# Six experts' weights instead of three are rounded to bf16 in DRAM, two of the 18 pieces behind the slot table's request

## The edit

`CASTED` names six experts in place of three, so 18 pieces are rounded in DRAM in place of nine, and 27 pieces in place of 36 are loaded as f32. Sixteen of the 18 are requested in units 6 to 30, the last two behind the request of the slot table and ahead of the first gather of rows. The bf16 copies are read by SyncE's requests, as before.

```diff
-CASTED = (4, 7, 10)
-CAST_UNITS = range(7, 24, 2)
+CASTED = (4, 6, 8, 10, 12, 14)
+CAST_UNITS = (6, 8, 9, 11, 12, 14, 15, 17, 18, 20, 21, 23, 25, 27, 29, 30)
...
                         g_.wait_ge(s_tb, 16 * 2 * NT)
                         g_.wait_ge(s_pe, MS("t:wo15_1"))
                         g_.dma_start(tabS[:].rearrange("p a c -> p (a c)"),
                                      tab_d[0:NTAB, :].rearrange("(p a) c -> p (a c)", p=128)).then_inc(s_tab, 16)
+                        to_bf16(len(pieces) - 2)
+                        to_bf16(len(pieces) - 1)
```

## What the kernel has to compute

```python
x = x + rwkv(layernorm(x))                 # x: (8, 2048, 1024)
# rwkv: time mix, k, v, r = three 1024x1024 products, the WKV scan, sigmoid(r) * wkv, a 1024x1024 product
h = layernorm(x)
probs = softmax(h @ router_w + router_bias)              # 16 experts
top_w, top_i = top_k(probs, 2)                           # 2 per token, normed
routed = combine[:, 15:16] * h                           # the 16th expert passes h on
for e in range(15):
    y = (silu(h @ gate_w[e]) * (h @ up_w[e])) @ down_w[e]   # 1024 -> 512 -> 1024
    routed = routed + combine[:, e:e+1] * y
shared = (silu(conv3(h)) * (h @ shared_up_w)) @ shared_down_w
x = x + shared + routed
```

## The kernel as it stood

| what | before |
|---|---|
| median of 3 runs | 815.18 us (814.55 to 817.24) |
| the profiled execution | 812.57 us, span 810.9 us on the slowest core |
| spans of the 8 cores | 792.5 to 810.9 us |
| TensorE busy | 660.3 us, 81% |
| VectorE busy | 416.0 us, 51% |
| ScalarE busy | 307.2 us, 38% |
| software DMA queue | 88.93 MB, 67.2% of 16 engines' span |
| main hardware DMA queue | 39.01 MB, 15.5% |
| largest links of the chain that ended last | the adds of expert rows to the output, "DMA out<-ysb,idxS", 18%; TensorE in all 41% |
| f32 weight pieces loaded | 36, 1024 KB each as written, 28.0 us from request to landing |
| pieces rounded in DRAM | 9, 1024 KB each, 9.8 us |
| bf16 pieces loaded | 9, 1024 KB each, 13.9 us |

### Profiler output for the unedited kernel

How to read it: one execution, slowest core, us unless ns; L and a number is a source line. 1 busy time by engine, 2 the same in 40 slices (tenths; PEclk the granted TensorE clock), 3 DMA queues, 4 the chain that set the end, 5 groups by cost and what they waited for, 6 DMA issues and landing times.

```text
span 810.9 us, 12049 instructions; the slowest of 8 cores (792.5 to 810.9 us)
## 1 busy us (share of the span) xinstructions
PE 660.3 (81%) x3784; PEld 332.0 (41%) x3784; DVE 416.0 (51%) x749; ACT 307.2 (38%) x573; POOL 209.8 (26%) x253
## 2 busy tenths in 40 slices
PE   1687599779777985989999669959995799999892
PEld 1242244335332432444446335524552454545451
DVE  6899979989798886735332112312232122212231
ACT  6672487968482376420012112312221122212021
POOL 1010000000061007044314124413343163432224
PEclk9999799979998997889999979988997899999897
DMA  8988477765659933999499999999999799999976
GB/s 208 160 201 145 78 162 179 174 163 109 139 147 208 192 67 67 172 165 173 143 203 204 248 187 171 168 246 167 179 192 213 169 148 181 188 170 160 196 121 102
DMA packets 32549, 135.13 MB, mean 167 GB/s; under 512 B 6949, under 2 KB 7077, under 8 KB 24672
## 3 DMA queue, kind: packets, MB, share of 16 engines
q0 software_dynamic: 19776, 88.93, 67.2%
q1 hardware_dynamic: 10112, 39.01, 15.5%
q10 hardware_dynamic: 2592, 6.36, 2.1%
HBM read 162.39 MB, written 48.12 MB: 260 GB/s over the span
## 4 chain that ended last, share of the span: by engine, by line
PE 41%; DMA 23%; DVE 15%; issue 10%; ACT 7%; POOL 2%; another core or an unknown queue 1%; DVEq 0%; POOLq 0%; ACTq 0%; SPq 0%
DMA out<-ysb,idxS 18%; PE ps L486 8%; PE ps L405 7%; PE ps L441 6%; PE ps L570 5%; PE ps L495 5%; PE ps L515 4%; DMA out<-ysb 3%; PE ps L512 3%; DVE EV L687 2%; DVE PQ L681 2%; DVE mix L647 2%; PE ps L538 2%; DVE mix L655 1%; POOL out L1192 1%
## 5 line engine op out<-in xcount | busy, mean ns | idle before, releaser
L405 PE MATMUL ps<-mix,wqkv 128*128 128x512 bf16 x768 | 185.0, 399 | 33.4 <-DVE mix L655 24.6
L405 PEld LDWEIGHTS ps<-mix,wqkv 128*128 128x128 bf16 x768 | 76.2, 102 | 131.4 <-issue 55.4
L1042 ACT ACTIVATE sg<-ps 128x320 f32<-128x320 f32 (+1 forms) x76 | 35.2, 469 | 203.2 <-PE ps L495 107.6
L570 PE MATMUL ps<-wt,hE 128*128 128x512 bf16 (+1 forms) x360 | 91.6, 389 | 11.7 <-ACT ysb L1057 7.4
L1192 POOL DMA_INDIRECT out<-ysb,idxS x45 | 69.6, 1546 | 120.1 <-DVE hE L789 55.0
L495 PE MATMUL ps<-xgT,wt 128*128 128x320 bf16 x480 | 79.6, 311 | 21.6 <-ACT sg L1042 21.4
L834 DVE TENSOR_SCALAR ysb<-ps,tabS 128x512 f32<-128x512 f32 (+1 forms) x45 | 33.7, 748 | 117.0 <-PE ps L570 54.0
L515 PE MATMUL ps<-xgT,wt 128*128 128x320 bf16 x480 | 76.9, 304 | 0.0
L789 DVE TENSOR_TENSOR hE<-sg,ps 128x320 bf16<-128x320 f32 x60 | 29.0, 488 | 87.0 <-PE ps L515 75.9
L1173 POOL DMA_INDIRECT xg<-ln_d,idxS x45 | 45.8, 1018 | 100.7 <-PE ps L559 70.1
L1057 ACT ACTIVATE ysb<-ps,tabS 128x512 f32<-128x512 f32 (+1 forms) x45 | 30.9, 686 | 108.2 <-DMA out<-ysb,idxS 42.8
(11 more groups left out here) (167 smaller groups left out, 868.7 us busy)
## 6 DMA issues: line engine op xcount, KB each, us to landing
wt<-ew POOLq DMA_DIRECT2D x36, 1024.0 KB, 28.0
wb_d<-ew POOLq DMA_DIRECT2D x9, 1024.0 KB, 9.8
wt<-wb_d SPq DMA_DIRECT2D x9, 1024.0 KB, 13.9
xr<-x SPq DMA_DIRECT2D x15, 512.0 KB, 5.6
wqkv<-wqkv POOLq DMA_DIRECT2D x8, 768.0 KB, 8.7
x1r<-x SPq DMA_DIRECT2D x11, 512.0 KB, 8.0
out<-x1r SPq DMA_DIRECT2D x9, 512.0 KB, 8.3
ln_d<-ln2tok ACTq DMA_DIRECT2D x16, 256.0 KB
```

The lines of the kernel that those rows point to most:

```text
L405: mm = t.matmul(ps[:, bank, :], wqkv[:, d, b, kc, :], mix[s % 2][:, b, kc, :], start=(kc == 0), stop=(kc == CC - 1))
L570: mm = t.matmul(ps[0:w, 4 + h, :], hE[:, kc, o:o + w], w_dn(e)[:, kc, 512 * h:512 * (h + 1)], start=(kc == 0), stop=(kc == ICC - 1))
L1042: SC(s_.activation(sg[n % 2][:, 0:w], ps[:, 2 * (n % 2), 0:w], AF.Silu), f"si{n}")
```

## Measured

The edit cost 1.3% of the run time.

The kernel became slower: 825.91 us (median of 10 runs, 820.25 to 828.61) against 816.01 us; the ratio is 1.0131, 95% interval 1.0086 to 1.0177, or 10.7 us. The ratio is taken over undisturbed executions alone, since in some executions of any of these kernels the cores of one die show a lower granted clock and take some per cent longer. The forecast was 802 us.

A forecast was written before the change was run, and what follows sets the result against it. The DMA engines were taken to bound the expert stage and VectorE to pace the attention stage; 815.2 us less 18.5 for fewer f32 loads plus 5 for rounding pieces gave about 802 us, 786 to 817 in 8 of 10 cases.

The forecast's parts named there:

- What bounds the expert stage: Expert stage, 460 to 740 us: the sixteen DMA engines are the limit, share 1.00, TensorE busy 234.52 of 280 us.
- What the bf16 loads save, 18.5 us: Expert stage: nine f32 weight loads fewer take some 31 us off; 60% of it, 18.5 us, counted as gained.
- 60% of 31 us of engine time: Expert stage: part of the 31 us counted as gained; TensorE's order of work and waits for activations hold back the rest.
- The price of a bf16 piece, 3.6 us of all engines: Hardware queue: a bf16 load costs about 3.6 us, from 8.64 MB in 30 us; a 1 MB software-queue piece about 7.
- What the rounding pieces cost, 5 us: Ahead of the experts: nine more rounding pieces delay x, conv weights, slot table and first gather, 5 us lost.
- 64 us of engine time: Ahead of the experts: what nine more rounding pieces take of the DMA engines, at about 7 us each.
- 105 us that the engines had free up to 420 us: Up to 420 us: a quarter of engine time free, but next to nothing from 240 to 280 and 340 to 380 us.
- The way to the other side: Attention stage, paced by VectorE: late loads add 27 us, a third of 31 us regained, about 832 us; slower 0.16.
- A cost by amount: Main rival, set after the measurement: rounding pieces cost 3 to 4 us each wherever they stand; no chance given.
- The lower granted clock of TensorE: Attention stage, rival set after the measurement: TensorE's lower granted clock made the loss; no size or chance given.

## Review

### Why the prediction was wrong

The change was forecast to bring the kernel from 815 to 802 us. It brought it from 816.0 to 825.9, a ratio of 1.0131. The main cause: the nine extra rounding pieces (1 MB each, f32 weights rounded to bf16 from DRAM to DRAM) delay the first expert matmul by 32.3 us, where 5 us were counted, and the expert stage gives back only 15.5. With six experts loaded as bf16 and the nine extra pieces left out, the kernel ran at 0.972 of the time before. The marks are medians over the eight cores of one profiled execution of each kernel.

- **What bounds the expert stage: held.** The DMA engines' share between 460 and 740 us was 1.00 before and 1.00 after on core 6, at 184 and 204 GB/s.
- **What the bf16 loads save, 18.5 us: held in size.** It was 60% of 31 us of engine time, and the 60% was counted without a row behind it, so that it came so near is in part luck. With six experts as bf16 but only nine pieces rounded, in the units of the kernel before, the stage from the first to the last expert matmul took 354.3 us in place of 372.1, 17.8 less. In the changed kernel it took 356.6, and in four more kernels with the same bf16 loads 352.5 to 363.5. The price of a bf16 piece, 3.6 us of all engines, also held: after the change 18.90 MB on the hardware queue took 22.5% of 280 us, 63 us, or 3.3 us a MB.
- **What the rounding pieces cost, 5 us: this step failed.** It set 64 us of engine time against 105 us that the engines had free up to 420 us. A mean share says how much fits, not who waits meanwhile. The 5 us named late loads of x, late conv weights, a late slot table and the two pieces ahead of the gather, but no wait was priced. The 32.3 us are three waits:
  - *11.6 us in the attention stage.* With pieces in neighbouring units (8, 9, 11, 12, ...) the loads of x, which SyncE requests when a buffer comes free and the next layernorm needs soon, land late: on core 1 the median from request to landing went from 7.6 to 12.1 us, ScalarE waited up to 9.9 us and VectorE up to 4.7 us for x. Nine pieces packed into units 6 to 18 end the stage at 350.1 us, the same nine in every second unit at 339.9, twelve packed at 351.7, twelve in every second unit at 342.7. So most of it is where the pieces stand, packed or spaced, and little is their number, at about 3 us for three more spaced pieces. The packed and the spaced kernel of one number ran on two different chips, with twelve pieces the other way round than with nine, so the chip does not explain it. Whether the short distance or the particular units do it was not separated. The DMA share of this stage before, 0.67, gave no sign of it. The Trainium skill's page "DMA: Bandwidth & Descriptors", in the section "Issuing engines are not separate DMA queues", says that transfers started by different engines end on the same 16 DMA engines and interleave. The trace agrees: x is requested through SyncE's queue and the pieces through GpSimd's, and with the same nine pieces packed in place of spaced a load of x took 12.7 us to land on core 1 in place of 7.2.
  - *13.0 us up to the slot table's request.* The four pieces requested in units 25, 27, 29 and 30 stand among and ahead of the conv weights, the shared weights and expert 0's weights in the software queue, and behind all of them stands the scatter, the indirect DMAs that write the slot table's rows. Sixteen pieces against twelve show it: with the four the loads landed about 15 us later (the f32 expert weights after 47.9 in place of 32.9 us on core 1), GpSimd waited 29.9 us for the scatter on that core, and the time from the end of attention to the request was 63.0 us against 47.5 without them. VectorE then waits for the table in its order of program, 15.7 us on core 1 with the sixteen pieces and 8.3 in the changed kernel, and TensorE waits for VectorE, 8.2 us in the changed kernel.
  - *7.7 us from the table to the first expert.* The two pieces behind the table's request run ahead of the first gather of rows, and TensorE waits 9.7 us for it on core 1. Without the two this stretch took 30.5 us, with them 40.7, but the kernel without them had its table 11 us later and its first expert no earlier (449.7 against 448.9 us). From the end of attention to the first expert it was 93.5 against 100.0 us, so the price is 6 to 10 us.
- **The way to the other side** had the right mechanism for the attention stage, late loads of x while VectorE paces it, with 3 us for each of nine pieces, 27 us. The whole delay of 32.3 us is near that by luck: only 11.6 us of it fell in that stage, and the two other waits were not priced. It also let the expert stage regain only a third of 31 us, where it regained half. A slowdown was given 16 in 100.
- **The rivals.** A cost by amount, about 3.5 to 4.3 us for each piece wherever it stands, fits the times of nine, twelve, sixteen and eighteen pieces (0.972, 0.988, 1.005, 1.013 of the time before), and only moving the pieces spoke against it: by the end of the attention stage clearly, by the time of the whole kernel only for nine pieces (0.992 packed from two runs, 0.972 spaced). The lower granted clock of TensorE does not carry the loss: cores 6 and 7 had 0.79 from 90 to 270 us in the changed kernel and began the first expert 32 and 26 us later than before; cores 0 and 2 had 0.93, before 0.93 and 0.94, and began it 30 and 27 us later.

What stays open is why two rounding pieces requested behind the first gathers, in place of ahead of them, made the kernel about 835 us in place of 826: the expert stage took 378.8 us, against 352.5 with the two left out, and the longest wait for an output add went from 14.1 to 27.7 us on core 5, and from 11.5 to 17.1 up to 27.7 to 31.2 us over the cores. So in the full stage the two together cost more than the 14 us of engine time that two such pieces take at 7 us each, an estimate from the 96 us that the software queue took for 14.09 MB from 60 to 280 us in the kernel before.

### What to carry to other kernels

Work that is put into a stage "with free DMA" has to be priced by what is requested behind it or beside it and by who waits for that: list the transfers with a reader close behind, and look at their time to landing, not at the mean share. Spread such pieces so that they don't meet a load with a near deadline (here in every second unit, about 18 us apart), and end them before the last chain of small dependent transfers (scatter, table, gather). Test the gain and the cost of such a trade apart: reading an existing copy in place of a new one shows the gain alone in one run.

### What was not expected of the hardware

The same nine 1 MB rounding pieces ended the attention stage 10 us later when they stood in neighbouring units, although the mean share of the DMA engines hardly tells the two kernels apart. From 60 to 300 us on core 1, a stretch that holds all nine pieces in both, it was 0.74 with the spaced and 0.75 with the packed pieces, at 153 and 149 GB/s (core 5: 0.73 and 0.77). What differs is the median time from request to landing, for the pieces themselves and for the loads of x beside them (7.2 and 12.7 us); spaced first:

```profile
wb_d<-ew POOLq DMA_DIRECT2D x9, 1024.0 KB, 10.7
```

```profile
wb_d<-ew POOLq DMA_DIRECT2D x9, 1024.0 KB, 16.3
```

The spaced pieces were requested 18 to 27 us apart and took 10.7 us in the median, so one was down before the next was requested. The packed ones came in pairs 8 to 12 us apart, less than a piece takes to land, so two were under way at once.
